# First retention: rows gathered four groups ahead of the step instead of three, in the same two buffers

## The diff under test

The gather of group s+4 stands in GpSimd's step s, where that of group s+3 stood. The order of gathers and scatters on GpSimd is otherwise as it was; the two buffers, their size and all waits stay.

```diff
             def step(s):
-                if g := s.at(3):
+                if g := s.at(4):
                     gather(g)
                 if g := s.at(-2):
                     scatter(g, range(2 * GB))
```

## The computation

```python
# x: (128, 128) token ids; 128 sequences of T = 128 tokens, D = 128 channels
def _L0_tok_ref(token_ids, conv_w):            # three taps: sum of three table rows
    for k in range(3):
        ids = token_ids[:, clip(t + k - 1, 0, T - 1)]
        out = out + where(valid, conv_w[:, :, k].T[ids], 0)
    return out

def _L0_attn_ref(X, Wq, Wk, Wv, gn_weight, gn_bias):   # 8 heads
    q = xpos(X @ Wq)
    k = group_norm(xpos(X @ Wk), gn_weight, gn_bias)
    v = X @ Wv
    q = q * sigmoid(q)
    out = (q @ k.T * decay_matrix(S)) @ v              # by head
    return relu(out + X)

def _L0_ffn_ref(x, gate_w, gate_b, w1, b1, w2, b2):
    top_v, top_i = top_k(softmax(x @ gate_w + gate_b), 2)
    ...                                                # two of 8 experts for each token

h = _L0_tok_ref(x, ...)
h = h + _L0_attn_ref(_layernorm(h), ...)
h = h + _L0_ffn_ref(_layernorm(h), ...)
h = h + _L1_attn_ref(_layernorm(h), ...)
h = h + _L1_ffn_ref(_layernorm(h), ...)
```

## The kernel as it stood

| what | us |
|---|---|
| time, median of 3 runs (2125.86 to 2129.78) | 2128.21 |
| the profiled execution, its own time | 2130.03 |
| its span in the profile | 2128.3 |
| busy: TensorE matmuls | 1922.6 |
| busy: VectorE | 1511.5 |
| busy: ScalarE | 1330.7 |
| busy: GpSimd | 1194.4 |

### Its profile

How to read it: one execution, slowest core, us unless ns; L and a number is a source line. 1 busy time by engine, 2 the same in 40 slices (tenths; PEclk the granted TensorE clock), 3 DMA queues, 4 the chain that set the end, 5 groups by cost and what they waited for, 6 DMA issues and landing times. The chain is left out here.

```text
span 2128.3 us, 59058 instructions
## 1 busy us (share of the span) xinstructions
PE 1922.6 (90%) x19932; PEld 1434.3 (67%) x19932; DVE 1511.5 (71%) x4436; ACT 1330.7 (63%) x2940; POOL 1194.4 (56%) x1544
## 2 busy tenths in 40 slices
PE   5888888888886799999999779999999699999997
PEld 2545544455554577777777657777777599999997
DVE  4978888889886233333333379999998678888877
ACT  3756666666663122222222269999998588899885
POOL 5487887888876677888888711111211033333334
PEclk9999999999996899999999979999999899999999
DMA  3122222122211655555555413111110011111111
GB/s 100 39 63 68 66 65 68 61 68 69 65 50 40 183 163 160 159 160 162 161 163 163 134 65 134 40 39 39 39 39 11 16 36 42 41 41 41 42 41 36
DMA packets 113823, 168.80 MB, mean 79 GB/s; under 512 B 19234, under 2 KB 66747, under 8 KB 113572
## 3 DMA queue, kind: packets, MB, share of 16 engines
q1 hardware_dynamic: 87940, 105.09, 17.6%
q0 software_dynamic: 25760, 62.09, 9.1%
HBM read 121.79 MB, written 45.32 MB: 79 GB/s over the span
## 5 line engine op out<-in xcount | busy, mean ns | idle before, releaser
L1277 ACT ACTIVATE b_hT<-b_hbank,b_w 128x512 f32<-128x512 f32 (+1 forms) x156 | 98.2, 630 | 321.1 <-PE b_hbank L1247 321.1
L1221 POOL DMA_INDIRECT done<-b_y,b_row x270 | 263.5, 976 | 48.8 <-issue 45.0
L353 POOL DMA_INDIRECT sent<-a_xn_mid,a_pos_cur x256 | 258.8, 1011 | 47.1 <-issue 43.6
L1303 DVE TENSOR_SCALAR b_hT<-b_hbank,b_w 128x512 f32<-128x512 f32 (+1 forms) x156 | 105.7, 678 | 223.5 <-PE b_hbank L1247 223.5
L1257 PE MATMUL b_bank<-b_w,b_hT 128*128 128x128 f32 x2160 | 255.9, 277 | 1.0 <-DVE b_hT L1303 1.0
L1257 PEld LDWEIGHTS b_bank<-b_w,b_hT 128*128 128x128 f32 x2160 | 249.1, 193 | 1.2 <-DVE b_hT L1303 1.2
L1247 PE MATMUL b_hbank<-b_xT,b_w 128*128 128x512 f32 (+1 forms) x624 | 246.5, 538 | 0.8 <-ACT b_xT L1284 0.8
L1495 POOL TENSOR_TENSOR c_k_early<-c_xn,const_k_decay 64x512 f32<-64x512 f32 x32 | 40.7, 1272 | 332.1 <-ACT c_xn L1703 332.1
L361 POOL TENSOR_TENSOR tv<-tv 128x64 f32<-128x64 f32 x368 | 136.0, 370 | 67.3 <-DVE a_pos_cur L903 56.3
L1247 PEld LDWEIGHTS b_hbank<-b_xT,b_w 128*128 128x128 f32 x624 | 113.5, 192 | 86.9 <-issue 82.5
L1220 POOL TENSOR_TENSOR b_spacer<-b_fill 128x192 f32<-128x192 f32 x266 | 137.8, 518 | 53.1 <-DVE b_y L1311 42.5
(11 more groups left out here) (249 smaller groups left out, 4487.7 us busy)
## 6 DMA issues: line engine op xcount, KB each, us to landing
b_w<-pack_dram SPq DMA_DIRECT2D x78, 258.0 KB
b_w<-pack_dram SPq DMA_DIRECT2D x78, 256.0 KB, 3.1
c_rows<-done SPq DMA_DIRECT2D x32, 512.0 KB, 3.8
b_x<-sent SPq DMA_DIRECT2D x57, 260.0 KB, 2.7
d_b_all<-b_rows SPq DMA_DIRECT2D x32, 256.0 KB, 3.5
out_dram<-h_all SPq DMA_DIRECT2D x32, 256.0 KB, 2.3
b_b<-pack_dram SPq DMA_DIRECT2D x78, 64.5 KB
tv<-tv_dram SPq DMA_DIRECT2D x1, 4736.0 KB, 16.4
```

Of the source, the lines that this page charges most:

```text
L353: pool.indirect_dma_start(out=sent_d, out_offset=bass.IndirectOffsetOnAxis(ap=pos_cur[:, g.par, b, k:k + 1], axis=0), in_=xn_mid[:, g.par, ...
L1221: pool.indirect_dma_start(out=done_d, out_offset=bass.IndirectOffsetOnAxis(ap=row[:, s.k, j:j + 1], axis=0), in_=y[:, s.par, j, :], in_off ...
```

## Forecast, written ahead of the run

A loop of two steps through GpSimd was taken to set the pace, then GpSimd's own 19.16 us a step. At most 21.2 us plus 6.2 us make 27.4, less a little, taken as 26 us: 2102 us, range 2091 to 2117.

## Measured

The edit saved 0.69% of the run time.

| | before | after |
|---|---|---|
| time, median of 5 runs each | 2125.86 us | 2109.66 us |
| lowest to highest | 2124.30 to 2129.78 | 2108.83 to 2115.58 |
| span of the profiled execution | 2128.3 us | 2111.4 us |

The ratio is 0.9931 (95% interval 0.9914 to 0.9947): 16.2 us less between the medians, 16.9 us between the two profiled spans. The instructions of every engine are the same, apart from where the gathers stand in GpSimd's order.

The account below looks back on a forecast made before the run.

Parts of the forecast that it names:

- a loop through GpSimd, and no full engine, set the pace: Steady part of the first retention: a loop of two steps through GpSimd takes 40.86 us, 20.43 a step; no engine full.
- TensorE's wait for rows would go: TensorE's first matmul on gathered rows, 100 to 600 us: its 21.1 us in 12 waits should go, gathers gaining about 20 us slack.
- GpSimd's own work, 19.16 us a step, would be the next limit: Steady steps: once the mutual waits go, GpSimd's 19.16 us a step bind, so the gain is at most 21.2 us.
- 21.2 had been put down: GpSimd's waits for positions, 21.2 us in 10 waits between 100 and 600 us, taken as the most the steps could gain.
- The two forecast figures for this limit: GpSimd's work of 19.16 us a step, from two steps of 40.86 us less 2.55 idle, and the gain of at most 21.2 us.
- one block of gathers, moved into the long first wait of GpSimd, would be worth another 6.2 us: Before the first scatter: one block of gathers moves into GpSimd's wait of 22.3 us there, gaining 6.2 us.
- scatters that end late would hold the second normalisation: Second normalisation: late scatters hold it, already 6.1 us in 3 waits, taking a little off the summed 27.4 us.
- the rest would shift ahead whole: The rest of the kernel: it shifts ahead whole, with no size of its own.

## Afterwards

### Why the prediction was right in direction and 10 us too large

The main cause of the gain is the loop of two steps through GpSimd. In the kernel before, positions, eight scatters, four gathers, the rows' arrival and a step of the other engines followed one another, and in that turn of two steps (40.86 us in one stretch, 40.26 on average) TensorE and GpSimd waited for each other. Gathered a group earlier, the rows lie ready: TensorE's wait for them, 21.1 us between 100 and 600 us, is gone, GpSimd's wait for positions there falls from 21.2 to 5.0 us, and 26 steps take 504.5 us instead of 523.4. That it was the length of the loop was shown from the other side: the kernel before with GpSimd's short additions left out, every gather in its old place, took 2107.68 us (0.9906 of before) against 2109.66 for the change (0.9931). It has neither the wait for rows nor the steps of 21.9 us, and its mean step is 19.23 us. Some 0.2 us of a step may be VectorE's there, which is less busy when GpSimd makes no additions.

Point by point:

- That a loop through GpSimd, and no full engine, set the pace: right.
- That TensorE's wait for rows would go: right, to nothing between 100 and 600 us.
- That GpSimd's own work, 19.16 us a step, would be the next limit: wrong for most of the stage, and the first part of the shortfall. In the changed kernel ScalarE waits for GpSimd's scatters to land only up to 220 us (3.1 us in 6 waits); from there to 590 us no engine waits for GpSimd's transfers. With the additions left out in the changed kernel GpSimd idles 94.5 us between 100 and 600 us, and the mean step goes from 19.40 to 19.18 us only. The next limit is set by the engines that compute. In the short steps it is VectorE, with what it waits for: busy 17.5 us of 19.0 or 19.1; with 0.55 us more on VectorE they take 19.6 us, with less on VectorE they fall to 18.4 to 18.8. In the long steps, 19.7 to 19.8 us, TensorE at the half clock hands a delay on: from 241 to 571 us each of the eight long steps follows 16 matmuls that took 1.76 to 2.09 us, each of the ten short ones the same matmuls in 1.15. With one matmul a step left out on TensorE, the long steps are gone. So the step became 19.40 us, not 19.16, and the steps gave 18.9 us where 21.2 had been put down. The half clock is no part of the gain: the mean granted clock over the 26 steps is 0.96 before and 0.95 after.
- The two forecast figures for this limit do not fit each other: 19.16 us was read from two steps of 20.43 us, but the mean step before was 20.13, and 21.2 us less over 26 such steps leaves 19.3 us. As a size of GpSimd's work the 19.16 us were about right: with two reductions of VectorE cut to a quarter and one matmul a step left out, ScalarE waits for scatters to land 23 times (16.6 us in all), and the mean step is 19.18 us.
- That one block of gathers, moved into the long first wait of GpSimd, would be worth another 6.2 us: wrong, and the term of the sum that was most mis-sized; none of it is seen in the time. The wait fell from 22.3 to 6.5 us, but GpSimd's work doesn't set most of the steps after the change, so a block less in its queue shows as new idle time where the gathers end: a wait for positions of 5.05 us just before 590.86 us.
- That scatters that end late would hold the second normalisation: right and small, 11.4 us in 9 waits after against 6.1 us in 3; six of the nine are those up to 220 us, the other three lie in the last steps.
- That the rest would shift ahead whole: right, 1445.2 and 1445.3 us behind the last write of positions.

The forecast was 26 us less, the medians say 16.2. Of the profiled pair: 18.9 us from the steps and 0.8 behind them, less 2.7 us that the first steps were slower at a lower granted clock, makes 17.0, beside 16.9 between the spans. Whether those 2.7 us belong to the change stays open: a kernel with the new order and one more reduction a step on VectorE was 1.3 us earlier at that point.

What was misread was the GpSimd timeline. The lines without a wait seemed to be GpSimd's own work, of a fixed length; part of them is time in which GpSimd stands behind VectorE. In the changed kernel GpSimd goes through the same twelve transfers in short steps and in long ones, without a wait for a semaphore, and from 240 to 570 us its first scatter starts 2.3 to 2.6 us behind the write of the positions in every step. One place where it stretches can be read directly: an addition that takes 0.30 us alone takes 0.87 us beside VectorE's product of two tiles (first line VectorE, second GpSimd; start us, duration us):

```profile
316.37 1.31 DVE L775 TENSOR_TENSOR a_kv<-a_kv,a_tabs 128x1024 f32<-128x1024 f32 x1
```

```profile
316.96 0.87 POOL L361 TENSOR_TENSOR tv<-tv 128x64 f32<-128x64 f32 x1
```

Both end within 0.15 us of each other. That such stretches are all that ties GpSimd's place in the step to VectorE's was not shown by a run of its own. The Trainium skill says of this, in GPSIMD Engine Reference, section Specifications, that GpSimd's interfaces to the on-chip memory are shared with VectorE and contend with VectorE's instructions that have two inputs there; the trace agrees: 0.87 us beside VectorE's product, which has two such inputs, and 0.30 alone.

### What to carry to other kernels

When two engines wait for each other by turns, look for the loop that holds them, and count how many steps it spans: work issued one group earlier takes its latency out of the loop without a faster instruction. The gain then ends at the next limit, which is to be read from the busy time of every engine in one step, with its clock, and not from the engine that waited. Work moved into a gap at the start of a queue gained nothing here, where that queue had slack afterwards: it came back as a wait at the end.

### What the runs showed of the hardware

- Additions of GpSimd, whose result nobody needs, cost VectorE as well: with them VectorE's product of two tiles (L775) takes 1.267 us on average between 200 and 580 us, without them 1.215, and VectorE is busy 17.26 us in a full-clock step instead of 17.46.
- TensorE, busy for about nine tenths of this stage, still falls to the half clock for some microseconds at a time: 0.50 granted between 200 and 203 us in the kernel after, and again in many steps. What it costs depends on TensorE's slack: in the kernel after the steps behind it take 19.7 to 19.8 us instead of 19.0 to 19.1, with VectorE 0.55 us busier steps at 0.95 and at 1.00 take 19.66 and 19.59 us. The Trainium skill says, in TensorE: Matmul & The Clock Gate, section Part 1: The HAM clock gate, that the array has two clocks, 1.2 and 2.4 GHz; the trace agrees, with 2.09 and 1.15 us for the same 16 matmuls.
